# A fused state-space, attention and FFN block: the scan's prelude goes between the states, the attention products move to other PSUM banks, and VectorE takes over a subtraction from GpSimd

## The diff under test

- The list lets an item belong to the slot before (`<`) or after (`>`). The prelude of the next scan now stands among the states `n:9` to `n:15` of the present one, and the end of a scan (`head`, `y`, `a`) among the first states of the next; decays and inputs of the next scan's state 0 are made at state 15.
- To allow this `delta` and the stacked B and C rows are doubled, `dBu` is tripled, the products with C are written into `dBu` in place of `hc`, `gz` goes into `zst`, and the prelude has work tiles of its own.
- The products of the attention-like linear layer (`attn`) and of the attention (`xattn`) are made in the two shared misc PSUM banks, one 128-row tile each (`at0`, `at1`, `xa0`, `xa1`), not in the banks `D` that the FFN down products use.
- VectorE makes the low halves of the FFN activations (`low`), which GpSimd made.
- The phases, the loop and the barriers between them are gone: all ten slots are one straight program.

```diff
     "attention": """
-        q d0 d1 k ctxload l1g:0 hmid:0 l1:0 hmid:1 l1g:1 bdt l1:1 l1g:2 e0 l1:2 e1 l1d:0 l1g:3 dl0 l1:3 l1d:1
-        l1g:4 t0 l1:4 dl1 sp:0 l1d:2 e2 l1g:5 t1 sp:1 l1:5 l1d:3 e3 l1g:6 l1:6 l1d:4 t2 l1g:7 t3 sp:2 l1:7 acc0
-        hmid:2 l1d:5 l1g:8 nstart bc0 l1:8 zn l1d:6 h0 bc1 n:0 l1g:9 l1:9 h1 l1d:7 l1g:10 bc2 n:1 l1:10 bc3 n:2
-        l1d:8 l1x:10 l1d:9 bc4 n:3 z l1d:10 l1end x1load bc5 n:4 ffg:0 ff:0 ffg:1 ff:1 bc6 n:5 gate zload ffg:2
-        ff:2 ffd:0 bc7 n:6 bc8 n:7 ffg:3 ff:3 bc9 n:8 ffd:1 ffg:4 ff:4 bc10 n:9 ffd:2 ffg:5 bc11 n:10 ff:5 ffd:3
-        bc12 n:11 ffg:6 ff:6 ffd:4 bc13 n:12 ffg:7 ff:7 ffd:5 bc14 n:13 ffg:8 ff:8 ffd:6 bc15 n:14 ffg:9 ff:9
-        n:15 ffd:7 ffg:10 nend head:0 ff:10 ffd:8 ffx:10 y0 y1 head:1 ffd:9 ffd:10 >xp0 >xp1 ffend a0 a1 c0 c1
-        >conv:0 >conv:1 xattn x3 >score >attn >u""",
+        l1g:0 bc1 <nend n:0 l1:0 q l1g:1 <head:0 acc0 k ctxload l1:1 <y0 <y1 e0 l1d:0
+        bc2 n:1 <head:1 l1g:2 l1:2 e1 l1d:1 <a0 <a1 t0 l1g:3 bc3 n:2 l1:3 score at0 at1 hmid:0 e2 l1d:2 hmid:1 t1
+        l1g:4 l1:4 bc4 n:3 e3 hmid:2 t2 l1d:3 l1g:5 h0 h1 l1:5 l1d:4 bc5 n:4 t3 l1g:6 l1:6 l1d:5 l1g:7 l1:7
+        l1d:6 bc6 n:5 l1g:8 l1:8 l1d:7 l1g:9 l1:9 l1d:8 bc7 n:6 l1g:10 l1:10 ffg:0 l1x:10 l1d:9 ff:0 l1d:10 ffg:1
+        l1end x1load bc8 n:7 ff:1 ffg:2 ffd:0 ff:2 z ffg:3 bc9 n:8 ffd:1 ff:3 ffg:4 gate ff:4 ffd:2 >xp0 >xp1
+        bc10 n:9 ffg:5 ffd:3 ff:5 >conv:0 ffg:6 bc11 n:10 >conv:1 ffd:4 ff:6 ffg:7 >u ffd:5 bc12 n:11 >bdt ff:7
+        ffg:8 ffd:6 >dl0 >dl1 bc13 n:12 ff:8 >sp:0 ffg:9 ffd:7 ff:9 ffg:10 bc14 n:13 >sp:1 ff:10 ffd:8 ffx:10
+        >sp:2 ffd:9 bc15 n:14 >du ffd:10 ffend >bc0 n:15 c0 c1 xa0 xa1 x3 >d0 >d1""",
...
+    before, after = slot.prev or Slot(), slot.next or Slot()
     out = []
     for item in ORDER[name].split():
-        kind, _, n = item.lstrip(">").partition(":")
-        owner = after if item[0] == ">" else slot
+        kind, _, n = item.lstrip("<>").partition(":")
+        owner = after if item[0] == ">" else before if item[0] == "<" else slot
         if kind in STAGE_OF and not owner.has[STAGE_OF[kind]]:
             continue
-        if kind == "zn" and owner.ssm[0]:
-            continue
-        if kind in ("ctxload", "zload") and not (slot.prep or slot.ssm and after.ssm):
+        if kind == "ctxload" and not (slot.prep or after.ssm):
             continue
         out.append((owner, kind, int(n or 0)))
     return out
...
-        xin = sb("xin", [P, KD, TAPS - 1 + T])
-        delta, du = sb("delta", [P, KD, T]), sb("du", [P, KD, T])
-        dBu = [sb(f"dBu{i}", [P, KD, T]) for i in range(2)]
-        hc = [sb(f"hc{i}", [P, KD, T]) for i in range(2)]
+        xin = sb("xin", [P, KD, T + 4])
+        edge = sb("edge", [P, KD, TAPS - 1])
+        delta, du = [sb(f"delta{i}", [P, KD, T]) for i in range(2)], sb("du", [P, KD, T])
+        dBu = [sb(f"dBu{i}", [P, KD, T]) for i in range(3)]
+        tmp1, lnw = sb("tmp1", [P, KD, T]), sb("lnw", [P, KD, T])
+        tmp2 = sb("tmp2", [P, 2, T])
         bcs = [sb(f"bcs{i}", [P, 2, T]) for i in range(3)]
         acc = sb("acc", [P, KD, T])
-        gz = sb("gz", [P, KD, T])
         carry = sb("carry", [P, KD, DS])
         x1 = [sb(f"x1_{i}", [P, NT, DM]) for i in range(2)]
         a = sb("a", [P, NT, DM])
...
-        cT, u2, qk, xc, tmp1, tmp2 = hc[0], hc[1], hc[0], dBu[0], dBu[1], acc
...
+        cT, u2, qk = tT, xin[:, :, 0:T], tmp1
...
+        gated = a[:, :, :].rearrange("p t n -> p (t n)").rearrange("p (c n) -> p c n", c=KD)
...
-                        elif kind == "attn":
-                            open_d(slot, kind)
+                        elif kind in ("at0", "at1"):
                             if before(i, "wvo"):
                                 pe.wait_ge(wvo_copied, KD + 1)
-                            for t in range(NT):
-                                for c in range(KD):
-                                    last = nc.tensor.matmul(D[t][:, :], tT[:, c, t * P:(t + 1) * P], wvo[:, c, :],
-                                                            start=(c == 0), stop=(c == KD - 1))
-                            last.then_inc(d_prod, 1)
+                            t = int(kind[2])
+                            for c in range(KD):
+                                last = nc.tensor.matmul(M[:, :], tT[:, c, t * P:(t + 1) * P], wvo[:, c, :],
+                                                        start=(c == 0), stop=(c == KD - 1))
...
+                            elif n == 0 and slot.ssm[0] == 1:
+                                keep_state(DS - 1, b)
+                                act.wait_ge(carried, kept(s, DS - 1, b))
...
                         elif kind == "acc0":
-                            if before(i, "u"):
-                                act.wait_ge(u_ready, before(i, "u"))
-                            act.wait_ge(delta_ready, s + 1)
+                            act.wait_ge(u_ready, s + 1)
+                            if s:
+                                act.wait_ge(y_ready, s)
...
                         elif kind == "n":
                             if n < DS - 1:
                                 decays(slot, s, n + 1)
+                            elif slot.next.ssm:
+                                decays(slot.next, s + 1, 0)
...
+                    def low(slot, kind, f):
+                        c = chunk[slot, kind, f]
+                        m = HCH[f] if kind == "l1" else P
+                        dve.wait_ge(ph_ready, c + 1)
+                        nc.vector.tensor_tensor(pl[c % 3][0:m, :], pb[c % 3][0:m, :], ph[c % 3][0:m, :], ALU.subtract)\
+                            .then_inc(pl_ready, 1)
 
...
-                            if before(i, "attn"):
-                                dve.wait_ge(d_prod, before(i, "attn") + before(i, "xattn"))
                             for t in range(NT):
-                                ins = nc.vector.scalar_tensor_tensor(dbuf[:, t, :], D[t][:, :], r1[:, t:t + 1], bvo[:, :],
-                                                                     ALU.mult, ALU.add)
-                                if t < NT - 1:
-                                    step(ins)
-                            ins.then_inc(d_free, 1)
+                                arrived(slot, f"at{t}")
+                                r = rnd[slot, f"at{t}"] % 2
+                                nc.vector.scalar_tensor_tensor(dbuf[:, t, :], MISC[r][:, :], r1[:, t:t + 1], bvo[:, :],
+                                                               ALU.mult, ALU.add).then_inc(misc_free[r], 1)
                         elif (kind, n) == ("hmid", 1):
 
-                            dve.wait_ge(d_free, freed(slot, "attn"))
+                            for t in range(NT):
+                                round_read(dve, slot, f"at{t}")
                             xx = x1[slot.ffn[0]]
-                            if before(i, "attn"):
-                                dve.wait_ge(x1a_done, before(i, "attn"))
-                                round_read(dve, slot, "score")
+                            dve.wait_ge(x1a_done, before(i, "at0"))
+                            round_read(dve, slot, "score")
...
+                        elif kind == "du":
                             dve.wait_ge(delta_ready, s + 1)
-                            nc.vector.tensor_tensor(du[:, :, :], delta[:, :, :], u2[:, :, :], ALU.mult)\
+                            if s:
+                                dve.wait_ge(dbu_ready, DS * s)
+                            nc.vector.tensor_tensor(du[:, :, :], delta[s % 2][:, :, :], u2, ALU.mult)\
                                 .then_inc(du_ready, 1)
                         elif kind in ("e0", "e1", "e2", "e3"):
...
-                            nc.vector.scalar_tensor_tensor(gz[:, :, :], gz[:, :, :], 1.0, zst[:, :, half * T:(half + 1) * T],
-                                                           ALU.add, ALU.mult).then_inc(gate_ready, 1)
+                            part = zst[:, :, half * T:(half + 1) * T]
+                            nc.vector.scalar_tensor_tensor(part, tmp1[:, :, :], 1.0, part, ALU.add, ALU.mult)\
+                                .then_inc(gate_ready, 1)
...
-                            if n == 1:
-                                dve.wait_ge(acc0_ready, s + 1)
...
-                                    nc.vector.tensor_tensor_scan(dA[b][:, j, :], dA[b][:, j, :], dBu[n % 2][:, e, :], first,
+                                    nc.vector.tensor_tensor_scan(dA[b][:, j, :], dA[b][:, j, :], dBu[k % 3][:, e, :], first,
                                                                  ALU.mult, ALU.add).then_inc(scan_done, 1)
                                 if b == 0:
                                     round_read(dve, slot, f"bc{n}")
-                                    if k >= 2:
-                                        dve.wait_ge(acc_done, k - 1)
```

(74 more changed lines are left out.)

173 lines of the change are left out of this document (94 added, 79 removed).

## The program it belongs to

```python
# x: (4, 512, 512) float32; ctx_1024: (4, 512, 256) float32
x = x + ssm(ctx_1024, layernorm(x), ...)      # state-space scan, 16 states, 512 channels
x = x + routed_ffn(layernorm(x), ...)
x = x + attn(layernorm(x), ctx_1024, Wq, bq, Wk, bk)
x = x + ternary_ffn(layernorm(x), w1, w3, w2)

def ssm(hidden, z, ...):
    x = einsum('ed,bld->bel', in_proj_w, hidden)
    u = silu(depthwise_conv(x, conv_w, 4 taps, causal) + conv_b)
    dt_lo, Bm, Cm = split(einsum('ke,bel->bkl', x_proj_w, u))
    delta = softplus(einsum('er,brl->bel', dt_proj_w, dt_lo) + dt_proj_b)
    # for every t and each of the 16 states n, with A = -exp(A_log):
    #   state = state * exp(delta_t * A) + delta_t * u_t * B_t ;  y_t += state * C_t
    return swapaxes((y + D * u) * silu(z), 1, 2)

def routed_ffn(x, ...):
    routed = sigmoid(x @ w_router + b_router) > 0.5
    h = x + (rmsnorm(x, norm1_w) @ wv.T + bv) @ wo
    h2 = rmsnorm(h, norm2_w)
    return where(routed, h + (silu(h2 @ w_gate) * (h2 @ w_up)) @ w_down, x)   # 1408 hidden

def attn(t, ctx, ...):                        # t @ softmax((ctx Wq + bq)(ctx Wk + bk)^T)^T
    return einsum('bln,bmn->blm', t, softmax(energy(ctx)))

def ternary_ffn(x, w1, w3, w2):               # weights rounded to -1, 0, 1 times their mean size
    return (silu(x @ w1q.T) * (x @ w3q.T)) @ w2q.T                            # 1365 hidden
```

## The kernel as it stood

| | before |
|---|---|
| device time, median of 3 runs | 1668.65 us (1666.67 to 1670.89) |
| device time of the profiled execution | 1672.95 us |
| its span in the profile | 1671.2 us |
| granted TensorE clock, mean | 0.803 |
| TensorE busy | 1081.4 us (65%) |
| VectorE busy | 1101.4 us (66%) |
| ScalarE busy | 793.7 us (47%) |
| GpSimd busy | 749.6 us (45%) |

### One profiled run, no edit

The page is one execution under the profiler, slowest core; times in us unless marked ns, Lnnn a source line. Parts: engine busy times, 40 slices in busy tenths (PEclk is TensorE's granted clock), DMA queues, the critical chain, the costliest instruction groups (busy, mean ns, idle before and its releaser), DMA issues. The chain is left out here.

```text
span 1671.2 us, 17209 instructions
## 1 busy us (share of the span) xinstructions
PE 1081.4 (65%) x5789; PEld 688.0 (41%) x5789; DVE 1101.4 (66%) x1967; ACT 793.7 (47%) x1696; POOL 749.6 (45%) x451
## 2 busy tenths in 40 slices
PE   3411474353957588666857687677856786667978
PEld 2200243221535345444634344444634454434745
DVE  6666648998487745886677646875777647874223
ACT  3665443332565436543564436543665355533232
POOL 0356305563048701783168503881278305861111
PEclk7755577566978899788978798788878897888989
DMA  9211011221000000100000000100000000000000
GB/s 347 69 66 40 10 38 45 76 60 35 1 1 26 1 12 2 35 17 0 1 25 1 1 15 1 51 1 0 1 26 1 1 1 1 26 1 1 1 1 26
DMA packets 20416, 44.33 MB, mean 27 GB/s; under 512 B 2090, under 2 KB 3626, under 8 KB 20324
## 3 DMA queue, kind: packets, MB, share of 16 engines
q1 hardware_dynamic: 20324, 43.18, 7.6%
HBM read 38.98 MB, written 4.19 MB: 26 GB/s over the span
## 5 line engine op out<-in xcount | busy, mean ns | idle before, releaser
L1274 POOL TENSOR_TENSOR arena<-arena 128x256 f16<-128x256 f32 (+1 forms) x176 | 130.3, 740 | 647.2 <-ACT arena L695 645.0
L1258 POOL TENSOR_TENSOR dBu<-du,bcs 128x1024 f32<-128x1024 f32 x128 | 303.4, 2370 | 200.1 <-ACT bcs L800 188.2
L687 ACT ACTIVATE DA<-delta,negA 128x256 f32<-128x256 f32 x512 | 223.3, 469 | 227.3 <-DVE hc L1082 223.4
L1267 POOL TENSOR_TENSOR acc<-acc,hc 128x1024 f32<-128x1024 f32 x128 | 304.7, 2380 | 18.6 <-DVE hc L1082 18.4
L1090 DVE SCALAR_TENSOR_TENSOR arena<-arena,GU 128x256 f32<-128x256 f32 (+1 forms) x176 | 73.7, 419 | 242.2 <-ACT arena L837 242.2
L1082 DVE TENSOR_TENSOR hc<-DA,bcs 128x512 f32<-128x512 f32 x256 | 177.1, 692 | 25.8 <-POOL acc L1267 5.1
L1074 DVE TENSOR_TENSOR_SCAN DA<-DA,carry,dBu 128x256 f32<-128x256 f32 x256 | 178.1, 742 | 3.8 <-POOL dBu L1258 3.8
L570 PE MATMUL M<-b_stack,sel 96*128 96x256 bf16 x256 | 62.0, 336 | 180.1 <-ACT bcs L800 160.8
L1074 DVE TENSOR_TENSOR_SCAN DA<-DA,dBu 128x256 f32<-128x256 f32 x256 | 162.6, 681 | 6.2 <-POOL dBu L1258 4.5
L472 PE MATMUL D<-wd_sb,arena 128*128 128x512 f16 x176 | 80.5, 457 | 131.6 <-POOL arena L1274 131.2
L617 PE MATMUL GU<-tT,wg_sb 128*128 128x256 f16 x352 | 110.1, 313 | 7.2 <-DVE arena L1094 6.5
(11 more groups left out here) (215 smaller groups left out, 2540.7 us busy)
## 6 DMA issues: line engine op xcount, KB each, us to landing
zst<-in_x SPq DMA_DIRECT2D x4, 1024.0 KB, 5.6
x<-in_x SPq DMA_DIRECT2D x8, 512.0 KB, 3.4
out_dram<-x SPq DMA_DIRECT2D x8, 512.0 KB, 2.8
wd_sb<-in_wd SPq DMA_DIRECT2D x1, 2560.0 KB, 24.4
arena<-in_w2T SPq DMA_DIRECT2D x10, 256.0 KB, 2.8
wg_sb<-in_wg SPq DMA_DIRECT2D x1, 2112.0 KB, 11.6
wu_sb<-in_wu SPq DMA_DIRECT2D x1, 2112.0 KB, 16.9
ctx_sb<-in_ctxT SPq DMA_DIRECT2D x4, 512.0 KB, 3.6
```

Source lines behind the costliest of these rows:

```text
L687: last = nc.scalar.activation(dA[b][:, j, :], delta[:, e, :], ACT.Exp, scale=negA[:, e * DS + n:e * DS + n + 1])
L1258: nc.gpsimd.tensor_tensor(dBu[n % 2][:, :, :], du[:, :, :], b, ALU.mult).then_inc(dbu_ready, 1)
L1267: nc.gpsimd.tensor_tensor(acc[:, :, :], acc[:, :, :], hc[n % 2][:, :, :], ALU.add)\
L1274: nc.gpsimd.tensor_tensor(pl[c % 3][0:m, :], pb[c % 3][0:m, :], ph[c % 3][0:m, :], ALU.subtract)\
```

## Measured

Change in run time: +18.0%.

| | before | changed |
|---|---|---|
| device time, median | 1669.77 us (1666.67 to 1671.99) | 1969.99 us (1966.75 to 1972.03) |
| ratio to before, 95% interval | | 1.180 (1.177 to 1.183) |
| span of the profiled execution | 1671.2 us | 1966.6 us |
| granted TensorE clock, mean | 0.803 | 0.777 |
| VectorE busy | 1101.4 us (66%) | 1232.2 us (63%) |

The changed kernel is 18% slower. The first page lines of its profile: busy time of each engine, and the span in 40 slices.

A forecast was written before the change was run, and what follows sets the result against it. List order, not one engine, was taken to bound the scan slots. Six slots save 138 us, the ternary-rounding one perhaps 10, less 13 for new collisions: 1669 - 135 = 1534 us, range 1470 to 1610.

The forecast's parts named there:

- No single engine bounds the slots: In the scan slots, 187 us each, the order of the lists was said to bound the kernel, not one engine.
- Mixing fills the gaps, VectorE then runs at 84%: Scan slots: mixing stretches with and without states puts VectorE's 138 us of work into 164 us a slot, not 187.
- The wait of the down products goes away: TensorE's down products would stop waiting for low halves made by GpSimd in list order, 131 us for the routed ones.
- The subtraction adds 9 us a slot: VectorE takes on 22 low-half subtractions a slot at about 0.42 us each, 9 us.
- The wait for the bank D around the attention products and the barriers go away: Two further waits the change was said to remove, around the attention products and at the barriers; no separate size given.
- The first 187 us and the tail stay within a few us: The stretch before the first slot closing, 187 us, and the 176 us tail set by TensorE would hardly change.
- The strongest way to the other side: In-order engines stall at each interleaved hop: 190 us a slot, VectorE at 73%, ending near 1690 us; slower given 0.06.

## Looking back

### Why the prediction was wrong

The forecast was 1534 us, faster by 8%; the kernel took 1970 us, slower by 18%.

**The main cause.** The new order of the one list that all engines follow made a ring of them. A chunk's activation goes to its down product as a high f16 half and a low one, the rest. The ring runs: chunk n on TensorE, its tanh and then the high half of chunk n-1 on ScalarE, the low half on VectorE or GpSimd, the down product on TensorE right behind, and only then chunk n+1, with a state's scans and decays in the same queues. With the down products moved one chunk later in the list the kernel took 1872 us; with the high half made ahead of the tanh instead, 1889; with both, 1830. So 140 of the 300 us lost come back when the ring is cut. The list as a whole costs 141 us with the low halves on VectorE and 226 with them on GpSimd, measured against a list set back nearly to the old one (prelude ahead of the states, end of the scan in its own slot, down products two chunks behind).

The other 160 us are left in the kernel with both cuts, which still has the new list, its shared tile and banks and the subtraction on VectorE. With that nearly old list two parts can be told apart: the low halves on VectorE rather than GpSimd cost 82 us there (1829 against 1747), and 82 us more (1747 against 1666) come with what else is new. They lie between the states (679 us in all against 600 before), where the attention and linear-layer products now share one operand tile and run one after the other with idle time between them: 32.5 to 34.7 us a slot from the start of the one to the end of the other, 15.7 to 18.2 before. Whether the tile, the banks or the place in the list does it was not tried. Under the new list the 160 us can't be divided so: there GpSimd making the low halves gains nothing (1848 against 1830 with both cuts, 1973 against 1970 without), and TensorE waits longest for small steps, 112 us for `u`, 105 for a layer norm and 80 for the attention probabilities. How much of the 160 us these waits cost was not tried.

**No single engine bounds the slots: right.** VectorE was busy for 66% and TensorE for 65% of the span before, 63% and 58% after, and taking the 115 us of subtractions off VectorE left the time of the new list at 1973 us.

**Mixing fills the gaps, VectorE then runs at 84%: this is the step that failed.** The work was sized well (138 us of VectorE a slot, 140 measured), the share was not: 140 of 223 us, 63%, against 69% in two slots of before (249.7 us of 363). The 84% was set just above what stretches of the old order held (VectorE 78% among the states, TensorE 83% in the tail). There a chunk's down product stood two chunks behind, and every engine had something else to do between asking and getting. The 84% said nothing of an order in which each item needs the one just ahead of it on another engine. The diff showed this: `l1:5 ... l1d:3` (activation of chunk 5, down product of chunk 3) became `l1:6 l1d:5`, and the high half of a chunk stands, as it did before, behind the next chunk's tanh. The prediction read which items were mixed and not how far behind its maker each reader stands. The Trainium skill, "Perfetto Trace Analysis", section Optimization Strategy, says that regimes with different busiest engines may gain by being interleaved; the runs here show both sides. Spreading the prelude over the states saved 51 us (the kernel with the prelude in one piece took 2021 us), and the list as a whole lost 141 to 226.

**The wait of the down products goes away: wrong.** TensorE's wait for low halves, of both FFNs, rose from 193 to 345 us. With the new list and GpSimd making them it was 353 us, and with both cuts and VectorE making them 134: who subtracts was not the point, but that the half is asked for before it can exist.

**The subtraction adds 9 us a slot: too small.** It took 115 us in all, 14 us for the 22 of a slot, since 24 of the 176 took over 1 us, 2.1 in the mean, and the others 0.43. All 24 overlap a GpSimd operation, as here (start, duration; GpSimd's addition runs until 1269.07):

```profile
1266.73 2.34 POOL L1289 TENSOR_TENSOR acc<-acc,dBu 128x1024 f32<-128x1024 f32 x1
1266.82 2.54 DVE L884 TENSOR_TENSOR arena<-arena 128x256 f16<-128x256 f32 x1 [1.64 <-ACT arena L701]
```

The scans and the products with C, which read PSUM and one SBUF tile, took the same 0.71 and 0.69 us with a GpSimd operation beside them and without. The Trainium skill, "SBUF — State Buffer", section Who interferes with whom, says that a VectorE instruction with two SBUF inputs contends with a GpSimd one that reads SBUF, and that the order of issue decides which of the two is blocked; the trace agrees. The convolution on VectorE, which also has two SBUF inputs, rose from 0.48 to 0.71 us an instruction in the mean: 13 of its 96 instructions overlap a GpSimd operation and took 2.2 us, the others 0.48.

**A softer price of moving it.** The prediction added only the subtraction's own time. The subtraction also puts a wait for the high half into VectorE's queue, 380 us in all in the changed kernel, and VectorE's wait for the chunks rose from 242 to 421 us. With nearly the old list states that came 6.35 us apart with GpSimd's low halves came 6.99 us apart with VectorE's, and the eight stretches of states took 885 us rather than 822.

**The wait for the bank D around the attention products and the barriers go away: nothing of them was seen to come back.** With nearly the old list and GpSimd's low halves, one program without barriers had the states 6.35 us apart, as before (6.38), and the stretch between the states was longer, not shorter. What the barriers cost before was not tried by itself.

**The first 187 us and the tail stay within a few us: not quite.** The first `head` product came at 211 us rather than 187, since it now stands behind the next scan's prelude and state 0; from the last one to the end took 165 us rather than 176. Together they added 13 of the 295 us, the seven intervals between them 282.

**The strongest way to the other side** (every engine is in order, and each hop stalls them all) is in the main what happened, and it was given a chance of 6% and too small a price: 190 us a slot where it was 227.

### What to carry to other kernels

When engines follow one list in order, the distance in the list between an item that makes something and the item that needs it on another engine is the buffer; count it for every hop before adding up busy time. Here one chunk more between a chunk and its down product gave 98 us. An utilisation read off one order is not a forecast for another. Mix in work that depends on nothing recent (the prelude here paid 51 us), and look twice before parting two groups of matmuls that run back to back: here they took 16 to 18 us a slot together and 33 to 35 apart.

### What the runs showed of the hardware

A group of 16 fp32 matmuls of 512 columns took 7.1 us at the shortest and 10.2 at the longest. One of these matmuls took 592 ns at the shortest and 1193 at the longest. In the kernel before, the linear layer's group stood right behind the attention's and the scores in seven of eight slots and took 7.11 us in each of them; in the first, without the attention's group ahead, it took 9.8. With nearly the old list and GpSimd's low halves it came after small groups with idle time between them and took 8.6 to 9.4 us in all eight. The attention's group took 7.1 to 9.8 us before and 7.1 to 10.2 there. Over the eight slots both groups grew from 127 to 146 us, some 18 of the 74 us between the two spans (1671.2 and 1745.5). Two windows around the two groups, of the kernel before and of the other one (us, busy of PE, PEld, DVE, ACT, POOL, granted clock):

```profile
1323.00:1342.00 19.00, 16.90 (x56) 8.62 (x56) 9.74 (x24) 8.36 (x14) 0.00 (x0) 1.00 0.00 0
```

```profile
1377.00:1413.00 36.00, 26.42 (x78) 15.19 (x79) 12.22 (x28) 9.93 (x16) 0.00 (x0) 0.76 0.00 1
```

A granted clock of 1.00 is 2.4 GHz all the time; at 0.76 TensorE ran part of it at 1.2 GHz. So idle time in a chain of small steps was paid twice here: TensorE waited, and then worked part of the time at the lower clock.
